# A four-block transformer kernel: round 0's norms computed in the attentions' tails, causal key tiles in the order 0, 7, 1, 6, 2, 5, 3, 4, smaller causal masks

## The edit

Round 0's context and denominators are loaded during the second half of each attention, into a buffer that is free then, by chunks of 512 tokens. VectorE normalises them behind its last maxima, TensorE projects them in the first two steps of the last pair but one, and VectorE does both norms of round 0 (all 16 tiles of each, where ScalarE did half) before the attention is over; ScalarE only takes the two square roots, in step 3 of the last two pairs. The last reciprocals of the attention come behind all this on VectorE. Round 1 is as before, its loads issued behind the attention. The causal key tiles go in the order 0, 7, 1, 6, 2, 5, 3, 4, and the query tiles of the maxima beside them 7, 0, 6, 1, 5, 2, 4, 3. A mask takes two matmuls of 64 columns where it took one of 128 and one of 64. The four stores of a pair's sums are issued by GpSimd, not by SyncE. Some loops over rounds and pairs are unrolled, and two loads of swapped constants at the start are gone.

```diff
-                s.m_order = list(range(TB))[::-1 if causal else 1]
+                s.order = [k // 2 if k % 2 == 0 else TB - 1 - k // 2 for k in range(TB)] if causal else list(range(TB))
+                s.m_order = [TB - 1 - kt for kt in s.order] if causal else s.order
...
-                for kt in range(TB):
+                for kt in s.order:
...
             def attention_dma(sp, at, parts_stored, pj):
...
+                first = PAIRS // 2 + RING + 1
+                for p in range(PAIRS):
+                    it, u = divmod(p, RING)
+                    if p + 1 < PAIRS:
+                        load_maxima(sp, at, p + 1, (u + 1) % RING, (u + 1) % 2)
+                    if p + RING < PAIRS:
                         load_pair(sp, at, it + 1, u)
...
+                    if p == first:
+                        denominators_stored(sp, at, 0)
+                    if first <= p < first + 2 * CH:
+                        project_load(sp, pj, at, 0, *divmod(p - first, 2))
+                sp.wait_ge(at.pv_done.handle, at.pv_done.at(PAIRS - 1, TB))
+                sp.wait_ge(pj.ctx.handle, pj.ctx.at(1, 0))
+                project_load_all(sp, pj, at, 1)
...
+                def store(p):
+
+                    pool.wait_ge(at.ctx_evac.handle, at.ctx_evac.at(p, 1))
+                    for k in range(4):
+                        par, a = k // 2, k % 2
+                        dst = at.ctxT[p * 2 + a].rearrange("d (j q i) -> d q j i", q=2, i=P)[:, par]
+                        pool.dma_start(dst, cst[p % 2][32 * k:32 * k + DH + 1, :].rearrange("r (j i) -> r j i", i=P))\
+                            .then_inc(at.ctx_stored[p % 2].handle, 16)
+
+                for p in range(RING):
+                    stage(p)
                 split_maxima(0, 0)
...
+                for p in range(PAIRS):
+                    it, u = divmod(p, RING)
+                    if p + 1 < PAIRS:
+                        split_maxima(p + 1, (p + 1) % 2)
+                    if p:
+                        store(p - 1)
+                        if p + RING - 1 < PAIRS:
+                            stage(p + RING - 1)
+                    if it and u == 1:
+                        sums_in(it - 1)
+                    if it and u == 3:
+                        reciprocals_out(it - 1)
+                add_branch(pool, pj.norm, pj.added, 0)
+                store(PAIRS - 1)
                 sums_in(PAIRS // RING - 1)
                 reciprocals_out(PAIRS // RING - 1)
...
                         if kt == TURN and not last:
                             maxima_copy(p + 1, (u + 1) % 2)
+                        if (p, kt) in norms:
+                            deviation(act, norms[p, kt], 0)
...
-            attention_exp(act, at1)
-
-            with act.Fori(0, ROUNDS) as it:
-                norm(act, pj1.norm, it, bank_tile, yl_tile)
-                norm(act, nM, it, lambda j: xr(it, j), xn_tile)
+            attention_exp(act, at1, {(PAIRS - 2, 3): pj1.norm, (PAIRS - 1, 3): nM})
+
+            for it in range(ROUNDS):
+                if it:
+                    norm(act, pj1.norm, it, bank_tile, yl_tile)
+                    norm(act, nM, it, lambda j: xr(it, j), xn_tile)
...
-                if beside is not None:
-                    beside(dve)
+                behind(dve)
                 reciprocals(PAIRS // RING - 1)
...
+            def enter_first(dve, pj, nm):
+
+                project_norm(dve, pj, 0)
+                norm(dve, nm, 0, lambda j: xr(0, j), xn_tile, summed(dve, pj.added, 0), True)
+
+            def behind_first(dve):
+                ffn_weights(dve)
+                enter_first(dve, pj1, nM)
+
+            attention_max(dve, at1, behind_first)
...
-                    for s, eye in enumerate((identb, identx)):
-                        half = a ^ s
-                        c = slice(HP * half, P) if kind == M_QK else slice(0, HP * (half + 1))
-                        last = pe.matmul(out[:, c], eye[rows, :], masks[rows, kind, s, c], start=False, stop=s == 1)
+                    for g in range(2):
+                        last = pe.matmul(out[:, g * HP:(g + 1) * HP], corner_eye[rows, kind, g, :], corner[rows, kind, :],
+                                         start=False, stop=g == 1)
...
+                        if p == PAIRS - 2 and kt < 2:
+                            if kt == 0:
+                                pe.wait_ge(at.mx_done.handle, at.mx_done.at(PAIRS - 1, at.n_units))
+                            project_out(pj, 0, w, range(2 * kt, 2 * kt + 2))
                         if kt == TURN and not last:
                             turn_maxima(p + 1, (u + 1) % 2, at.exp_done.at(p, at.before[None] + 1))
...
-            attention(at2)
-
-            with pe.Fori(0, ROUNDS) as it:
-                project_out(pj2, it, W_OUT)
+            attention(at2, pj2, W_OUT)
+
+            for it in range(ROUNDS):
+                if it:
+                    project_out(pj2, it, W_OUT)
                 turn_tiles(nF, tF, it)
```

More of the change, by code:

```diff
@@ L284, in __init__ @@
                 s.ctx_evac = signal(f"{name}_ctx_evac", 1, RING)
-                s.ctx_stored = [signal(f"{name}_ctx_stored{u}", 4 * 16, 16) for u in range(2)]
+                s.ctx_stored = [signal(f"{name}_ctx_stored{u}", 4 * 16) for u in range(2)]
                 s.den_in = signal(f"{name}_den_in", 16)
@@ L293, in stack_kernel, with __init__ @@
         class Project:
-            def __init__(s, name, shuffled, ctxb, denb, bias):
-                s.shuffled, s.ctxb, s.denb, s.bias = shuffled, ctxb, denb, bias
+            def __init__(s, name, shuffled, later, bias):
+                s.shuffled, s.bias = shuffled, bias
+                s.ctxb, s.denb = ([sp, l] for sp, l in zip((spare[:, 0:CH * CW], spare[:, CH * CW:2 * CH * CW]), later))
+                s.ctxn = [spare[:, 2 * CH * CW:3 * CH * CW], flat[2]]
                 s.biased = signal(f"{name}_biased", CH)
-                s.loaded = signal(f"{name}_loaded", 2 * RB * 16)
+                s.loaded = signal(f"{name}_loaded", 2 * CH * 16)
                 s.ctx = signal(f"{name}_ctx", CH)
@@ L429, in project_load @@
                 sp.wait_ge(at.rec_stored.handle, at.rec_stored.at(pairs // RING, 0))
[L430 to L433, removed]
-                        .then_inc(pj.loaded.handle, 16)
-            def attention_dma(sp, at, parts_stored, pj):
[L437 to L444, removed]
+            def project_load(sp, pj, at, it, u, side):
+                heads = bass.ds((it * RB + u // 2) * H, H)
+                t = slice(u % 2 * CW, (u % 2 + 1) * CW)
+                if side == 0:
+                    sp.dma_start(pj.ctxb[it][:, cols(u)], at.ctxT[heads, 0:DH, t]).then_inc(pj.loaded.handle, 16)
+                else:
+                    sp.dma_start(pj.denb[it][:, cols(u)], at.rden[heads, t].unsqueeze(1).to_broadcast([H, DH, CW]))\
+                        .then_inc(pj.loaded.handle, 16)
@@ L446, in attention_dma, with project_load_all @@
+            def project_load_all(sp, pj, at, it):
+                denominators_stored(sp, at, it)
+                for u in range(CH):
+                    for side in range(2):
+                        project_load(sp, pj, at, it, u, side)
+            def attention_dma(sp, at, parts_stored, pj):
                 sp.wait_ge(parts_stored.handle, parts_stored.at(ROUNDS, 0))
                 load_maxima(sp, at, 0, 0, 0)
-                for it in range(PAIRS // RING - 1):
-                    for u in range(RING):
-                        load_maxima(sp, at, it * RING + u + 1, (u + 1) % RING, (u + 1) % 2)
-                        load_pair(sp, at, it + 1, u)
-                        store(it, u)
@@ L453, in attention_dma @@
[L453 to L460, removed]
+                first = PAIRS // 2 + RING + 1
[4 more added lines that the diff above has]
+                    if p + RING < PAIRS:
+                        load_pair(sp, at, it + 1, u)
+                    if p == first:
+                        denominators_stored(sp, at, 0)
+                    if first <= p < first + 2 * CH:
+                        project_load(sp, pj, at, 0, *divmod(p - first, 2))
@@ L526, in third_parts, with stage_values, stage @@
                     pool.tensor_tensor(parts[:, 2, :, c], qk[:, :, c], parts[:, 1, :, c], ALU.subtract).then_inc(sp_.third.handle, 1)
-            def stage_values(pool, at, evac):
+            def stage_values(pool, at, evac, pj):
                 pool.wait_ge(evac.handle, evac.at(ROUNDS, 0))
-                def stage(it, u):
-                    p = it * RING + u
+                def stage(p):
+                    u = p % RING
                     pool.wait_ge(at.ctx_evac.handle, at.ctx_evac.at(p, 1 - RING))
@@ L564, in reciprocals_out @@
                     pool.dma_start(spread(at.rden[heads(it)]), rec[:]).then_inc(at.rec_stored.handle, 16)
[L566 to L579, removed]
-                split_maxima(0, 0)
[L581 to L584, removed]
```

(118 more changed lines are left out.)

37 lines of the change are left out of this document (16 added, 21 removed).

## What the kernel has to compute

```python
# x: (4, 1024, 128) fp32; every _layernorm here is over the last axis
x = x + ln(attn_L0(ln(x)))      # 16 heads of 8, causal, no biases
x = x + ln(moe(ln(x)))          # 16 experts, top 2, plus a shared one
x = x + ln(attn_L1(ln(x)))      # 16 heads of 8, not causal, biases, heads cut out of a reshape
x = x + ln(ffn(ln(x)))          # three blocks of quantised linear + low rank, norm, gelu

def attn_L0(x):
    q, k, v = heads(x @ Wq.T), heads(x @ Wk.T), heads(x @ Wv.T)
    logits = einsum('bhqd,bhkd->bhqk', q, k) * 8 ** -0.5
    logits = where(k_index > q_index, -max_float, logits)
    p = exp(logits - logits.max(-1)); p = p / p.sum(-1)
    return merge(einsum('bhqk,bhkd->bhqd', p, v)) @ Wo.T
```

## Baseline

| | before |
|---|---|
| time, median of 3 (lowest, highest) | 1822.01 us (1819.58, 1829.63) |
| the profiled execution: time, span | 1817.88 us, 1816.3 us |
| TensorE busy | 1497.2 us, 82% |
| VectorE busy | 1337.1 us, 74% |
| ScalarE busy | 1164.8 us, 64% |
| GpSimd busy | 170.0 us, 9% |
| mean granted TensorE clock | 0.9 |
| the chain that ended last | PE 52%, ACT 24%, DVE 13%, issue 7%, DMA 1% |

### One profiled run, no edit

How to read it: one execution, slowest core, us unless ns; L and a number is a source line. 1 busy time by engine, 2 the same in 40 slices (tenths; PEclk the granted TensorE clock), 3 DMA queues, 4 the chain that set the end, 5 groups by cost and what they waited for, 6 DMA issues and landing times.

```text
span 1816.3 us, 37987 instructions
## 1 busy us (share of the span) xinstructions
PE 1497.2 (82%) x14368; PEld 623.5 (34%) x14376; DVE 1337.1 (74%) x1884; ACT 1164.8 (64%) x2355; POOL 170.0 (9%) x416
## 2 busy tenths in 40 slices
PE   3489999999996599549964799999999999956655
PEld 2245555555543344334431122222222222223423
DVE  3758888888870544664458899999999999626766
ACT  4338877877774322522231599999999999944343
POOL 4300100100010000210002000000000000000000
PEclk9669999999996699868986799999999999987878
DMA  4321111111112100040004011111110101030000
GB/s 97 137 73 39 39 37 36 39 38 37 37 25 53 47 1 1 10 70 25 0 0 68 12 25 31 26 30 29 27 31 25 33 24 33 8 86 12 24 0 23
DMA packets 104495, 62.99 MB, mean 35 GB/s; under 512 B 69600, under 2 KB 85168, under 8 KB 104336
## 3 DMA queue, kind: packets, MB, share of 16 engines
q1 hardware_dynamic: 100976, 57.46, 13.5%
q0 software_dynamic: 1616, 1.89, 0.4%
q10 hardware_dynamic: 1744, 1.45, 0.4%
HBM read 40.03 MB, written 19.92 MB: 33 GB/s over the span
## 4 chain that ended last, share of the span: by engine, by line
PE 52%; ACT 24%; DVE 13%; issue 7%; DMA 1%; ACTq 0%; SPq 0%; DVEq 0%; POOL 0%; POOLq 0%
ACT Pr L677 20%; PE bank L1156 15%; PE bank L1134 10%; PE bank L1285 4%; PE wide L1271 3%; PE bank L1271 3%; PE wide L1102 3%; DVE negm L901 3%; DVE st L818 2%; ACT cst L685 2%; DVE qk L884 2%; PE wide L1049 2%; PE bank L1083 1%; PE wide L1083 1%; DVE yl L836 1%
## 5 line engine op out<-in xcount | busy, mean ns | idle before, releaser
L901 DVE TENSOR_REDUCE negm<-wide 128x1 f32<-128x1024 f32 (+3 forms) x896 | 945.3, 1105 | 116.5 <-PE wide L1083 91.7
L677 ACT ACTIVATE Pr<-bank 128x512 f32<-128x512 f32 (+3 forms) x1792 | 893.9, 553 | 121.5 <-PE bank L1083 57.3
L1156 PE MATMUL bank<-Pr,Vop 128*32 128x256 f32 (+1 forms) x6912 | 549.6, 378 | 27.3 <-ACT cst L685 26.6
L1102 PE MATMUL wide<-Kop,Qop 48*128 48x512 bf16 (+3 forms) x1792 | 528.5, 373 | 47.3 <-DVE negm L901 39.9
L1134 PE MATMUL bank<-Qop,Kop 51*128 51x512 bf16 (+3 forms) x1984 | 542.7, 344 | 12.4 <-issue 6.7
L1134 PEld LDWEIGHTS bank<-Qop,Kop 51*128 51x128 bf16 x1984 | 139.4, 94 | 337.3 <-ACT Pr L677 261.5
L1156 PEld LDWEIGHTS bank<-Pr,Vop 128*32 128x32 f32 x6912 | 142.6, 108 | 273.9 <-ACT Pr L677 124.6
L1102 PEld LDWEIGHTS wide<-Kop,Qop 48*128 48x128 bf16 x1792 | 118.7, 94 | 91.3 <-DVE negm L901 66.4
L1049 PE MATMUL wide<-ident,xn 128*128 128x128 f32 x128 | 30.5, 424 | 106.5 <-DVE xn L836 106.5
L1083 PE MATMUL wide<-masks,identb 64*128 64x128 bf16 (+1 forms) x512 | 102.7, 210 | 0.0
L1083 PE MATMUL bank<-masks,identb 64*128 64x128 bf16 (+1 forms) x512 | 102.6, 207 | 0.0
(11 more groups left out here) (212 smaller groups left out, 1592.0 us busy)
## 6 DMA issues: line engine op xcount, KB each, us to landing
ctxT<-cst SPq DMA_DIRECT2D x256, 18.0 KB
scr_0q<-parts SPq DMA_DIRECT2D x4, 768.0 KB, 3.9
scr_0k<-parts SPq DMA_DIRECT2D x4, 768.0 KB, 5.3
Qop<-scr_0q SPq DMA_DIRECT2D x64, 48.0 KB
Kop<-scr_0k SPq DMA_DIRECT2D x64, 48.0 KB
scr_1q<-parts SPq DMA_DIRECT2D x64, 48.0 KB, 2.2
scr_1k<-parts SPq DMA_DIRECT2D x64, 48.0 KB, 2.3
Qop<-scr_1q SPq DMA_DIRECT2D x64, 48.0 KB
```

The costliest lines, as they stand in the source:

```text
L677: act.activation(by_head(Pr[kt % 4])[:, a, c:c + n], at.bank[e][:, 0:n], ACT.Exp)\
L901: dve.tensor_reduce(negm[u % 2][:, heads[0]:heads[-1] + 1, qt], src, AX.X, ALU.max, negate=True)\
L1102: last = pe.matmul(w[:, 0:m], Qop[u][rows, tok(qt)], Kop[u][rows, c:c + m], start=True, stop=not diag)
L1156: last = pe.matmul(pv[32 * k:32 * k + 32, lo * P:hi * P], Vop[u][:, kt, a, :], by_head(Pr[kt % 4])[:, a, c:c + (hi - lo) * P], start=kt == ...
```

## Measured

The edit saved 0.74% of the run time.

The changed kernel takes 1811.55 us (median of 6 runs, 1808.68 to 1814.79) against 1825.6 us (median of 6, 1819.58 to 1829.63) for the kernel before on the same chips: a ratio of 0.9926, 95% interval 0.9902 to 0.995, or some 14 us faster. The forecast was 54 us faster, counted from the 1822.01 us of the page before, and its range ended at 1796 us.

The account below looks back on a forecast made before the run. TensorE was taken to bound the middle of the causal attention. Tails 40 us, clock 2 us and 32 causal pairs 12 us sum to 54 us off, giving 1768 us, range 1742 to 1796.

Parts of the forecast that it names:

- What bounds the causal pairs: Middle of the causal attention: TensorE is the limit, busy 47.31 us of 50, against 41.03 on VectorE and 39.89 on ScalarE.
- The masks: Causal pairs: a masked tile loses 64 of 192 columns, 0.03 us; 0.5 us off 14.3 a pair.
- The order: Causal pairs: a short second step brings TensorE earlier to the wait for evicted sums, giving back 0.1 to 0.2 us.
- The saving in the tails: End of each attention: 33 us with nearly no overlap is filled; after costs 20 us remain each, 40 together.
- The 2 us of clock: Tails of both attentions: the denser TensorE gives a little clock, 2 us.
- The price in the tails: Each tail: four table switches at 1.28 us cost 5 us; waits for VectorE's statistics and the projection 5 us more.
- VectorE behind the last reciprocals: End of each attention: VectorE, first in line for the last reciprocals, blocks the next stage some 3 us.
- The forecast's way to be slower: Pair borders: ScalarE left behind, GpSimd's stores delaying the maxima's split; 1.5 us a pair, used-up tail, 1835 us; chance 0.04.

## Afterwards

### Why the prediction was wrong

The forecast was 1768 us, 54 us faster, with 42 us from the two tails and 12 us from the causal pairs; the kernel takes 1811.55 us, 14 us faster (ratio 0.9926, interval 0.9902 to 0.995). The direction was right, the size was not.

The main cause of the small gain is that 74 us were lost inside the attentions, against 79 us gained behind them. 30 us went in the steady causal pairs by the new order of key tiles: with the old order put back alone, a pair fell from 14.98 to 13.62 us and the kernel took 1765.96 us; with the order alone added to the kernel before, a pair rose from 13.93 to 15.18 us and the kernel took 1861.4 us (one run). 44 us went in the last two pairs of the two attentions. Most of that came with the square roots among the exponentials: with copies in place of the roots (round 0's norms then divide by the variance, a wrong result), the last two pairs took 36.9 us in the first and 40.5 us in the second attention instead of 48.2 and 62.9, and the kernel 1784.69 us. Some 7 us were the order's: with the old order alone the first attention's last two pairs took 40.7 us. With both edits the kernel took 1731.34 us.

Point by point:

- *What bounds the causal pairs.* The forecast named TensorE, busy 47.31 us of 50, and this held for the kernel before. It did not hold after the new order: TensorE was busy 45.55 us, VectorE 37.24 and ScalarE 36.55 in the same 50 us at full clock. TensorE was still the busiest, but with every engine less busy at an unchanged clock the added time is in the waits between them. TensorE's idle time shows half of it, 0.6 us a pair before and 1.2 after; the rest stands in the profile as its busy time, with no more matmuls to do than before.
- *The masks.* Forecast 0.5 us off a pair; masks, stores and unrolled loops together gave 0.31 us. The term was oversized and its sign right; what the masks gave alone was not tried.
- *The order.* This is the step that failed most. The forecast had it give back 0.1 to 0.2 us a pair, by the one wait for the evicted sums; the order costs 1.25 to 1.36 us. That wait alone grew by 0.23 us. But every wide step is now followed by a narrow one, which holds too few matmuls to cover the wide step's Exp: the wait for Exp of TensorE's weight loads for the product with the values rose from 0.6 to 1.2 us a pair, and one for VectorE's maxima, 0.5 us, came in, with only three score banks and two maxima tiles to run ahead on. That the sum of the steps is even over a pair is no help when the buffers reach over less than one step. That the order is the cause is shown by the two runs; how the 1.3 us divide among these waits, and that more buffers would help, is argued from traces and was not tried.
- *The saving in the tails.* Forecast 33 us for each plus 2 us of clock together; 40.2 and 38.5 us came off behind the attentions. The second tail was read 3 us short: 33 us run from the store of the last sums at 1613.65 us, but from their copy at 1610.42 it is 36 us. The turns of the next stage take 2.30 us instead of 3.85, at a granted clock near 0.9 instead of 0.50. The saving was forecast by the right mechanism and somewhat too small. The 2 us of clock are not seen: the mean granted clock is 0.898, beside 0.9 before.
- *The price in the tails.* Forecast 5 us of table switches and 5 us of waits for each attention, and 3 us of VectorE held up by the last reciprocals; the last two pairs grew by 16.9 and 27.0 us. This is the second step that failed. The four table loads of each attention, 1.28 us each, were counted rightly, but as time of ScalarE only. What the first two did was to stop TensorE for 2.85 us in the first attention and 2.50 us in the second, and the granted clock fell from 1.00 to 0.50 and stayed there to the end of the attention, 47 us in the second one. At 1.2 GHz TensorE was the limit, busy 46.15 of these 47 us, though it has no maxima to compute beside the last two pairs: its eight matmuls with the values take 1.08 us instead of 0.64. ScalarE did not wait for the statistics in the changed kernel. The 5 us of waits were about right in the second attention, where without the roots the added work cost 4.6 us at full clock. In the first they were not: without the roots ScalarE waited 2.26 us for VectorE's variances, TensorE stood 2.27 us and the clock fell too. The kernel before also had 0.57 of the full clock in 541 to 557 us of the first attention, with no root and no wait of TensorE above 0.60 us. So the roots are shown as the cause of the low clock in the second attention, and only in part in the first.
- *VectorE behind the last reciprocals.* Forecast 3 us a tail, about right in one of the two. In the second attention ScalarE had released VectorE's next operation at 1650.48 us and it ran at 1653.20, behind a reciprocal that waited for its data: 2.7 us. In the first it was 0.5 us.

The forecast's way to be slower had two conditions. One, that the new order leaves ScalarE behind at every pair's border, is true in part: the wait for the evicted sums, which lies there, grew by 0.23 us a pair, and the order as a whole cost 1.25 to 1.36 us, not far from the 1.5 it gave for both conditions. The other, that the stores issued by GpSimd hold up the split of the maxima, did not happen: with the old order and those stores a pair is faster than before. Its 1835 us does not follow from its terms: 1.5 us over 32 pairs are 48 us, and with nothing gained in the tails that is 1870 us.

On the switches the Trainium skill ("ScalarE: Activation LUTs", section "Table sets: the hidden batching unit") says that Exp and Sqrt lie in different sets of tables, and counts two loads, some 5.3 us, for one followed by the other. The trace agrees on the sets: a load stands before each root among the exponentials and one behind it. It differs on the time, 2 x 1.28 us for the two loads, and the trace decides.

### What to carry to other kernels

A short stop of an engine that is not the limit is priced by what it does to TensorE. Here a stop of 2.50 us was followed by 47 us at 1.2 GHz, and the two roots of that tail, with 5.1 us of table loads, cost 22 us. So look at the granted clock behind every stop, and let work that is moved beside other work bring no function from another table and no wait for a late operand. When steps of unequal size are reordered, compare the narrowest step with the latency it has to cover, not the sums over a pair, and look for all engines becoming less busy at once.

### What the runs showed of the hardware that was not expected

GpSimd's small subtraction of the maxima, 128x16, takes 0.22 us in the causal attention; in the changed kernel's second tail it took 4.96 us, just as long as VectorE's four multiplications of two operands in SBUF beside it (timelines of GpSimd and of VectorE in the changed kernel):

```profile
1581.66 4.96 POOL L544 TENSOR_TENSOR mrem<-negm,mp 128x16 f32<-128x16 f32 x1
```

```profile
1581.64 4.88 DVE L957 TENSOR_TENSOR parts<-parts 128x512 f32<-128x512 f32 x4
```

The Trainium skill ("SBUF — State Buffer", section "SBUF: two separate sides") says that a VectorE operation with two inputs in SBUF and a GpSimd operation that reads SBUF take the port pair they share by turns, for a whole instruction. These rows agree, and here GpSimd did not get in between the four. In the kernel with copies for roots it got in once; there VectorE's four start at 1575.99 us and take 4.87 us:

```profile
1576.00 1.30 POOL L544 TENSOR_TENSOR mrem<-negm,mp 128x16 f32<-128x16 f32 x1
1577.26 3.68 POOL L545 TENSOR_TENSOR mp<-negm,mp 128x16 bf16<-128x16 f32 x1
```

It was not the main cost: in that kernel the second attention's last two pairs took only 4.6 us more than before the change.
